# A first strip weighed in split 16-bit operands, and attention's result brought into SBUF during the experts

## The chip, the core and the metric

The kernel runs on one core of a Trainium2 chip. A core has five engines that run their own instruction streams and meet by semaphores: TensorE (matrix products, written to PSUM), VectorE, ScalarE, GpSimd and SyncE (SP), which issues most of the DMAs. The metric is the device time of one execution in microseconds (us), the median of several runs.

## The reference, cut to what matters

The input x is (8, 128, 56, 56): batch, channels, rows, columns. First comes a residual neighbourhood attention, then a residual mixture of experts.

```python
qkv = (layernorm_over_channels(x) @ qkv_w.T)          # 16 heads of 8
# each pixel attends to the 7x7 window around it, clipped at the borders
l = einsum('bhijd,bhijd->bhij', q * 8**-0.5, kac) + bias_i[:, :, bj]
attn = softmax(stack of the 49 logits)
out = sum over the window of attn[..., t, None] * vac
x = x + out @ proj_w.T + proj_b
t = tokens(x)                                          # 25088 tokens of 128
probs = softmax(layernorm(t) @ W_router)               # 8 experts
topk_p, topk_i = top_k(probs, 2); topk_p /= topk_p.sum()
h = relu(t_n @ W1[e] + b1[e]); y = h @ W2[e] + b2[e]   # 128 -> 512 -> 128
t = t + sum over e of combine[:, e] * y
```

All inputs and outputs are fp32.

## The kernel before

The program has two blocks. The first one does the attention and the routing. An image is cut into 14 strips of 4 rows; two strips are a pair, and there are 56 pairs. A strip has 14 tiles of 4x4 pixels, taken two at a time: 7 units in a strip, 14 in a pair, numbered m = 0 to 13. The loop `pairs` (first block) calls each engine's `body(I, J, par)`; pair I is normalised and projected to q, k and v while pair J = I - 3 attends and pair J - 2 is routed. The loop over pairs is unrolled by eight, and the steps have fixed places among the 14 units.

For a unit, TensorE computes scores (`scores`, L511): 128 rows are 8 heads by 16 pixels, 100 columns the keys of a 10x10 window. Scores are already split: q and k are held as a 16-bit high part (bfloat16) and a 16-bit rest (float16), and three products are summed. VectorE adds the position bias and takes the row maximum in one instruction (`add_bias`, L678), ScalarE takes the exponential from `sc` into `pr` (`exps`, L1061). Three units later (`L_T` = 3) TensorE transposes the probabilities (`transposes`, L520) and ScalarE copies them from PSUM into `pt` (`t_evict`, L1069), which has two buffers. Four units later (`L_V` = 4) TensorE multiplies them by the values (`weigh`, L533): four fp32 products with the 100x128 probabilities as the stationary operand and 65 columns of `vwin`, 64 values and a column of ones that gives the sum. VectorE divides and picks each row's own head (`sums`, `own_head`, `pick`, L690 to L708) with a lag of `L_P` = 5, GpSimd makes the 16-bit rest of that result (`split_l`, L962) with `L_H` = 6, and TensorE folds the heads of a whole strip (`fold_heads`, L546) with `L_F` = 7. Products `weigh` and `pick` alternate between two PSUM banks, so that `weigh` waits for the `pick` two units before.

The projected values of a pair go from PSUM by two ScalarE copies into `vrow` and by a DMA (`store_v`, L321) to the DRAM tensor `v_pix`; `windows` (L343, L346) brings the 10x10 windows of a strip back into `vwin`, 12 DMAs for each strip. `spread_q` (L331) spreads a pair's q over the heads with 16 DMAs. All of these are on SP's queue, in the order that `body` of the sync engine writes: the stores of the pair before, the next x, the second strip's windows, the spread of the next q, the next first strip's windows, and last the store of v. GpSimd also issues the scatters of the routed rows (`scatter`, L930, eight per pair at the units that `SCATTERS` lists).

The second block runs the experts over 105 tiles of 512 rows (`moe_tiles`) and then adds up the two rows of each token (`out_tiles`, 56 tiles of 448 tokens). For an expert tile SP loads the rows transposed (L1224) and their gates and places (L1227). In the combination SP loads y0, y1 and xo, the attention's result for the tile (`fetch`, L1241 and L1243), four tiles ahead (`ZR` = 4); VectorE adds y0 and y1 (`add_rows`, L1343), TensorE transposes the sum (L1297), VectorE adds xo (`add_x1`, L1350) into one of two `oo` buffers, and ScalarE's queue stores it (L1394). `add_x1` waits until the store from its buffer two tiles before has landed.

## Time and profile before

| | us |
|---|---|
| median of three runs (3026.31 to 3032.82) | 3026.8 |
| the profiled execution, its own time | 3022.68 |
| its span, from the first to the last instruction | 3020.9 |
| TensorE busy in the span | 2688.8 (89%) |
| VectorE busy | 2269.4 (75%) |
| ScalarE busy | 2114.3 (70%) |
| GpSimd busy | 1583.9 (52%) |

The attention's first matrix products of the steady loop run from about 130 us, its last ones end near 2225 us, the experts' first transposed rows are fetched at 2266 us, and the combination's first loads are issued at 2862 us. In the profile PE is TensorE's products, PEld its weight loads, DVE VectorE, ACT ScalarE, POOL GpSimd, SPq and ACTq the queues of DMA issues. An fp32 product appears as two instructions. `x12` after a line of the timeline means twelve instructions in a row, the time being that of the whole group. PEclk is the granted TensorE clock as a share of full speed.

### The profile page before, as it was taken

Reading aid. Unit: us, or ns where it says so; the run is one execution under the profiler, and the core shown is the slowest. Engines: PE = TensorE matmul, PEld = TensorE weight load, DVE = VectorE, ACT = ScalarE, POOL = GpSimd, SP = SyncE. Lnnn points to the kernel's source line nnn. Section 1 sums busy time; section 2 is a strip of 40 time slices with the busy share of each in tenths; the row PEclk is TensorE's granted clock in tenths of the full one; section 3 lists DMA queues with packets and bytes.
Section 4 is the critical chain, followed back from the end, with each engine's and each line's share of the span. In section 5 each row is a group of like instructions: output and inputs, shape, how many; then the busy total and the mean of one; then the engine's idle time right before and its main releaser. Section 6 shows DMA issues by size and latency. Waiting matters only on the chain. (4 is left out here: it accounts for less than half of the span.)

```text
span 3020.9 us, 112796 instructions
## 1 busy us (share of the span) xinstructions
PE 2688.8 (89%) x31346; PEld 2395.9 (79%) x31451; DVE 2269.4 (75%) x12559; ACT 2114.3 (70%) x5724; POOL 1583.9 (52%) x2025
## 2 busy tenths in 40 slices
PE   4789999999999999999999999999939999999733
PEld 2789999899989998999899989999936766776522
DVE  2668888788878887888788868888857888888655
ACT  1567878787878886887787868888847777777500
POOL 2135555455545554555455545555565777777600
PEclk9999999999999999999999999999969999999855
DMA  2665666555546664656566645566645444444399
GB/s 48 153 122 124 129 124 123 112 122 127 126 102 130 124 124 102 130 128 124 101 127 128 129 99 124 125 125 129 132 91 105 97 94 97 97 94 97 101 323 322
DMA packets 714047, 378.50 MB, mean 125 GB/s; under 512 B 422528, under 2 KB 669984, under 8 KB 713504
## 3 DMA queue, kind: packets, MB, share of 16 engines
q1 hardware_dynamic: 660704, 235.97, 40.3%
q10 hardware_dynamic: 24192, 81.67, 9.5%
q0 software_dynamic: 28608, 54.48, 6.1%
q8 instruction: 235, 3.85, 0.6%
q14 instruction: 308, 2.52, 0.3%
HBM read 233.43 MB, written 98.11 MB: 110 GB/s over the span
## 5 line engine op out<-in xcount | busy, mean ns | idle before, releaser
L1061 ACT ACTIVATE pr<-sc,nmx 128x100 f32<-128x100 f32 x3136 | 923.9, 369 | 61.9 <-DVE nmx L678 60.9
L962 POOL TENSOR_TENSOR oml<-om 128x256 f16<-128x256 f32 x784 | 479.6, 612 | 907.3 <-DVE om L708 890.4
L533 PE MATMUL bank<-vwin,pt 100*128 100x65 f32 x6272 | 806.2, 272 | 36.3 <-DVE om L708 28.1
L678 DVE CUSTOM_DVE_ANT_0 sc<-bank,near 128x100 f32<-128x100 f32 x3136 | 633.5, 257 | 253.7 <-PE bank L511 207.8
L533 PEld LDWEIGHTS bank<-vwin,pt 100*128 100x128 f32 x6272 | 773.4, 194 | 54.3 <-ACT pt L1069 39.5
L511 PE MATMUL bank<-kimg,held 128*128 (+2 forms) x9408 | 628.2, 216 | 40.9 <-issue 22.9
L511 PEld LDWEIGHTS bank<-kimg,held 128*128 128x128 bf16 (+1 forms) x9408 | 561.3, 100 | 88.3 <-issue 56.7
L1069 ACT ACTIVATE pt<-bank 100x512 f32<-100x512 f32 x784 | 460.6, 587 | 223.5 <-PE bank L520 208.8
L1367 POOL DMA_INDIRECT yrows<-ye,meta x420 | 449.2, 1070 | 154.6 <-issue 109.8
L930 POOL DMA_INDIRECT xrows<-rows,idx x448 | 433.9, 969 | 114.9 <-issue 75.5
L520 PE MATMUL bank<-cst_sb,pr 128*100 128x128 f32 x3136 | 477.1, 275 | 0.0
L1385 ACT ACTIVATE hf<-bank,b_sb 128x512 f32<-128x512 f32 x420 | 294.3, 701 | 167.5 <-PE bank L1263 167.5
L708 DVE TENSOR_TENSOR om<-bank,orec 128x128 f32<-128x128 f32 x1568 | 382.3, 285 | 32.0
L1314 DVE TENSOR_TENSOR hl<-hf,hh 128x512 bf16<-128x512 f32 x420 | 290.4, 692 | 103.1 <-ACT hh L1385 92.7
L1263 PE MATMUL bank<-xT,held 128*128 128x512 bf16 x1156 | 268.1, 381 | 70.8 <-DMA xT<-xrows 42.2
L520 PEld LDWEIGHTS bank<-cst_sb,pr 128*100 128x100 f32 x3136 | 316.3, 129 | 0.2
L1277 PE MATMUL bank<-held,hh 128*128 x3360 | 292.6, 219 | 0.0
L1277 PE MATMUL bank<-held,hl 128*128 x1680 | 286.8, 219 | 0.0
L1277 PEld LDWEIGHTS bank<-held,hh 128*128 128x128 bf16 x3360 | 262.6, 98 | 24.6 <-issue 0.3
L1263 PEld LDWEIGHTS bank<-xT,held 128*128 x1260 | 115.4, 98 | 190.3 <-issue 65.1
L678 DVE DVE_READ_ACCUMULATOR2_ANT nmx<- 128x1 f32 x3136 | 258.5, 82 | 2.8 <-issue 0.5
L1385 ACT ACTIVATE hh<-bank,b_sb 128x512 bf16<-128x512 f32 x315 | 219.4, 697 | 0.0
(133 smaller groups left out, 3366.8 us busy)
## 6 DMA issues: line engine op xcount, KB each, us to landing
vwin<-v_pix SPq DMA_DIRECT2D x1120, 60.5 KB
near<-bias_rows ACTq DMA_DIRECT2D x112, 600.0 KB, 4.7
y<-yrows SPq DMA_DIRECT2D x112, 224.0 KB, 4.3
held<-qring SPq DMA_DIRECT2D x896, 14.0 KB
v_pix<-vrow SPq DMA_DIRECT2D x56, 225.8 KB
xin<-in_x SPq DMA_DIRECT2D x56, 224.0 KB
xres<-in_x SPq DMA_DIRECT2D x112, 112.0 KB
x<-xres SPq DMA_DIRECT2D x112, 112.0 KB
```

What stands on the lines that cost most here:

```text
L511: mm = pe.matmul(ps_s[m % 2][:, 2 * t + blk, :], a_, b_, start=n == 0, stop=n == 2)
L520: mm = pe.transpose(ps_t[m % 2][0:NKEY, k * 128:(k + 1) * 128], pr[:, ring(m, par), k, :], ident)
L533: mm = pe.matmul(ps_av[m % 2][:, 2 * t + blk, :], pt[:, m % 2, 2 * t + blk, :], vwin[:, st, 2 * u + t, 64 * blk:64 * blk + 65], start=True ...
L678: i = v.tensor_tensor_reduce(out=sc[:, ring(m, par), k, :], in0=ps_s[m % 2][:, k, :], in1=near[:, st, ct, k, :], scale=-1.0, scalar=-MASKE ...
L930: g.indirect_dma_start(out=xrows, out_offset=bass.IndirectOffsetOnAxis(ap=idx[:, par, j, n:n + 1], axis=0), in_=rowsi[:, par, j, n, :], in ...
L962: g.tensor_tensor(oml[:, st, u], om[:, st, u], om_h[:, st, u], ALU.subtract).then_inc(s["oml_done"], 1)
L1061: i = a.activation(pr[:, r, k, :], sc[:, r, k, :], ACT.Exp, bias=nmx[:, r, k:k + 1], scale=-1.0)
L1069: i = a.activation(pt[:, m % 2].rearrange("p a q -> p (a q)"), ps_t[m % 2][0:NKEY, :], ACT.Copy)
L1263: mm = pe.matmul(ps_h[f][:, :], a_[:, w], xT[:, r % XR, part, :], start=n == 0, stop=n == 2)
L1277: mm = pe.matmul(o[:, g * C:(g + 1) * C], a_[:, slot, tok], b_[:, w], start=f == 0 and g == 0 and n == 0, stop=f == FC - 1 and g == 3 and ...
L1367: g.indirect_dma_start(out=yrows, out_offset=bass.IndirectOffsetOnAxis(ap=meta[:, r, q, 1:2].bitcast(U32), axis=0), in_=ye[:, r % XR, q, : ...
L1385: j = a.activation(h[:, slot], ps_h[f][:, :], ACT.Relu, bias=b1_sb[:, bass.ds(e * FC + f, 1)])
```

## The change

It has three parts.

First, in the first strip of each pair (units 0 to 6) the weighing works on split operands. `vcut` holds v as a bfloat16 high half and a float16 rest: ScalarE now makes four copies instead of two (fp32 `vrow`, bfloat16 high half), VectorE a new step `a_v_l` at unit 12 the rest, and SP stores both tensors (`v_pix` and the new `v_cut`); the first strip's windows come from `v_cut`. Of the transposed probabilities the upper 16 bits of each fp32 word are the high part; GpSimd makes the rest with a new instruction `split_t` into `pl`. Each product of the first strip becomes three 16-bit products. The second strip stays in fp32. `L_V`, `L_P`, `L_H` and `L_F` grow by one; `weigh` of the first strip waits for GpSimd's split.

Second, some steps move. The exponential is written in place into `sc`, so that `add_bias` waits for the transposes of the unit four before. `true_gap` of the routing moves from VectorE to GpSimd's `root`. The scatters move to units 0 to 3 and 10 to 13.

Third, the attention's result x1 is brought into SBUF as a whole during the experts: one 224 KB load per expert tile for the first eight tiles and four for every eight tiles after that, into three places (a new tile, a part of `held` and `stage1`). The combination then loads y0 and y1 alone, in eight buffers instead of four, which share memory with the experts' hidden tiles; its loop is written out.

```diff
-ZR = 4
+ZR = 8
-L_T, L_V, L_P, L_H, L_F = 3, 4, 5, 6, 7
+L_T, L_V, L_P, L_H, L_F = 3, 5, 6, 7, 8
-V_DMAS = 16
+V_DMAS = 32
...
                     sp.dma_start(dst, vrow[:]).then_inc(s["v_store"], 16)
+                    dst = bass.AP(v_cut.tensor, I * (PAIR * VW), [[VW, HALF], [HALF * VW, NROW], [1, VW]])
+                    sp.dma_start(dst, vcut[:]).then_inc(s["v_store"], 16)
...
-                    pe.wait_ge(s["th_done"], n + 1)
+                    if st == 0:
+                        pe.wait_ge(s["t_out"], UNITS * J + u + 1)
+                    else:
+                        pe.wait_ge(s["th_done"], n + 1)
...
+                            if st == 0:
+                                p_h, p_l = pt_h[:, m % 2, 2 * t + blk, :], pl[:, m % 2, 2 * t + blk, :]
+                                v_h, v_l = vwin_h[:, 2 * u + t, cols], vwin_l[:, 2 * u + t, cols]
+                                for k, (a_, b_) in enumerate(((p_h, v_h), (p_h, v_l), (p_l, v_h))):
+                                    mm = pe.matmul(at_, a_, b_, start=k == 0, stop=k == 2)
...
+                def a_v_l(I):
+                    v.wait_ge(s["v_h"], I + 1)
+                    for blk in range(2):
+                        cols = slice(65 * blk, 65 * blk + 64)
+                        i = v.tensor_tensor(vcut_l[:, :, cols],
+                                            ps_a[0:HALF, :].rearrange("p (n c) -> p n c", n=NROW)[:, :, 64 * blk:64 * blk + 64],
+                                            vcut_h[:, :, cols], ALU.subtract)
+                    i.then_inc(s["v_out"], 1)
...
-                        v.wait_ge(s["exp_done"], n - RING + 1)
+                        v.wait_ge(s["t_done"], n - RING + 1)
...
-                LATE_STEPS = {9: a_q_l, 10: a_k_l}
+                LATE_STEPS = {9: a_q_l, 10: a_k_l, 12: a_v_l}
...
-                SCATTERS = {0: (0, 0), 2: (0, 1), 3: (0, 2), 5: (0, 3), 6: (1, 0), 9: (1, 1), 10: (1, 2), 12: (1, 3)}
+                SCATTERS = {0: (0, 0), 1: (0, 1), 2: (0, 2), 3: (0, 3), 10: (1, 0), 11: (1, 1), 12: (1, 2), 13: (1, 3)}
...
+                def split_t(J, m, par):
+                    n = UPP * J + m
+                    g.wait_ge(s["th_done"], n + 1)
+                    g.tensor_tensor(pl[:, m % 2], pt[:, m % 2], pt_h[:, m % 2], ALU.subtract).then_inc(s["t_out"], 1)
...
                                 split_l(*back(J, m, par, L_H))
+                            if L_T <= m < L_T + UNITS:
+                                split_t(*back(J, m, par, L_T))
...
+                def bring_x1(i, r):
+                    trips = NT // MR - 1
+                    if isinstance(i, int):
+                        if i < MR:
+                            sp.dma_start(stage1[:, i * TOK:(i + 1) * TOK], x1[:, (4 * trips + i) * TOK:(4 * trips + i + 1) * TOK])\
+                                .then_inc(s["z_home"], 16)
+                        return
+                    trip = (i - r) * (TOK // MR) - TOK
+                    if r in (1, 3, 5):
+                        at_ = trip * 3 + (r // 2) * TOK
+                        sp.dma_start(xo[:, bass.ds(at_, TOK)], x1[:, bass.ds(at_, TOK)]).then_inc(s["z_home"], 16)
+                    elif r == 7:
+                        sp.dma_start(more_x[:, bass.ds(trip, TOK)], x1[:, bass.ds(trip + 3 * trips * TOK, TOK)])\
+                            .then_inc(s["z_home"], 16)
...
-                    if not early(c, ZR):
-                        sp.dma_start(xo[:, r, :], x1[:, bass.ds(c * TOK, TOK)]).then_inc(s[f"z_x{r}"], 16)
```

## Rows read from the trace of the kernel before

**Rows 1.** Busy time of each engine in a stretch of attention, experts and combination.
```profile
core 0: us, PE busy (x) PEld busy (x) DVE busy (x) ACT busy (x) POOL busy (x), PEclk, DMA share, GB/s
400.00:2100.00 1700.00, 1639.75 (x19843) 1545.76 (x19841) 1334.84 (x9279) 1326.49 (x3966) 884.71 (x1249) 0.98 0.58 121
2320.00:2640.00 320.00, 302.87 (x3428) 223.91 (x3485) 256.72 (x408) 241.19 (x408) 249.26 (x233) 1.00 0.45 96
2875.00:3021.00 146.00, 52.35 (x208) 34.39 (x208) 86.64 (x105) 0.00 (x0) 0.00 (x0) 0.50 1.01 324
```

**Rows 2.** Timeline of TensorE in one pair: start, us, line, operation, count, idle before.
```profile
1201.55 0.91 PE L511 MATMUL bank<-kimg,held 128*128 x12
1202.29 0.60 PE L520 MATMUL bank<-cst_sb,pr 128*100 128x128 f32 x4
1202.73 1.00 PE L533 MATMUL bank<-vwin,pt 100*128 100x65 f32 x8
1203.57 0.80 PE L511 MATMUL bank<-kimg,held 128*128 x12
1204.20 0.60 PE L520 MATMUL bank<-cst_sb,pr 128*100 128x128 f32 x4
...
1213.71 0.79 PE L511 MATMUL bank<-kimg,held 128*128 x12
...
1232.30 0.80 PE L511 MATMUL bank<-kimg,held 128*128 x12
...
1235.07 1.08 PE L485 MATMUL bank<-qkv_w_sb,xn 128*112 128x128 f32 x8
...
1238.77 0.84 PE L511 MATMUL bank<-kimg,held 128*128 x12
```

**Rows 3.** Timeline of TensorE, first and last of 28 folds of a strip.
```profile
1200.62 0.17 PE L546 MATMUL bank<-fold_b,om 128*128 128x16 bf16 x1
...
1201.31 0.17 PE L546 MATMUL bank<-fold_b,oml 128*128 128x16 bf16 x1
```

**Rows 4.** Timeline of VectorE in the same pair.
```profile
1214.68 0.26 DVE L678 CUSTOM_DVE_ANT_0 sc<-bank,near 128x100 f32<-128x100 f32 x1 [0.69 <-PE bank L511]
...
1220.02 0.26 DVE L678 CUSTOM_DVE_ANT_0 sc<-bank,near 128x100 f32<-128x100 f32 x1 [0.52 <-PE bank L511]
...
1228.40 0.70 DVE L656 TENSOR_TENSOR qring<-bank,qring 128x224 f32 x2 [0.37 <-ACT qring L1017]
...
1231.83 0.62 DVE L664 TENSOR_TENSOR kimg<-bank,kimg 128x448 f32 x1 [1.17 <-ACT kimg L1024]
...
1234.82 0.26 DVE L678 CUSTOM_DVE_ANT_0 sc<-bank,near 128x100 f32<-128x100 f32 x1
...
1236.91 0.26 DVE L678 CUSTOM_DVE_ANT_0 sc<-bank,near 128x100 f32<-128x100 f32 x1 [0.44 <-PE bank L511]
```

**Rows 5.** Timeline of ScalarE, the two copies of v in the same pair.
```profile
1236.28 0.66 ACT L1033 ACTIVATE vrow<-bank 112x256 f32<-112x256 f32 x2 [1.12 <-PE bank L485]
```

**Rows 6.** GpSimd's and VectorE's timeline at one moment; groups by line: GpSimd's longer subtraction.
```profile
1227.06 0.61 POOL L962 TENSOR_TENSOR oml<-om 128x256 f16<-128x256 f32 x1 [0.70 <-DVE om L708]
...
1227.09 0.66 DVE L750 TENSOR_TENSOR hot<-tab,atf 112x64 bf16<-112x64 f32 x1
...
L935 POOL TENSOR_TENSOR rows<-xnf,rows 112x512 bf16<-112x512 f32 x56 | 65.2, 1164 | 0.1
```

**Rows 7.** Timeline of SP in the same pair, the sixteen spreads of q.
```profile
1218.11 13.88 SPq L331 DMA_DIRECT2D held<-qring x16
```

**Rows 8.** Chain of waits in the combination: start, us, what.
```profile
2928.35 4.30 DMA out<-oo
...
2933.96 4.07 DMA out<-oo
...
3014.84 1.90 DMA out<-oo
```

**Rows 9.** Groups by line in the combination, 2875 to 3021 us.
```profile
L1350 DVE TENSOR_TENSOR oo<-bank,xo 128x448 f32<-128x448 f32 x53 | 50.8, 958 | 23.4 <-DMA out<-oo 23.4
L1343 DVE TENSOR_TENSOR ys<-y 112x512 f32<-112x512 f32 x52 | 36.0, 692 | 35.2 <-DMA xo<-x 35.2
```

More of the change, by code:

```diff
@@ L743, in rank @@
                     i.then_inc(s["r_top"], 1)
+                    if not early(c, 1):
+                        v.wait_ge(s["r_gapr"], c)
                     v.tensor_tensor(gap[:], top[:, :, 1], top[:, :, 0], ALU.subtract).then_inc(s["r_gap"], 1)
@@ L780, in shares @@
                                     ALU.mult).then_inc(s["r_gate"], 1)
-                R_STEPS = {5: (moments,), 6: (spreads, choose), 7: (rank,), 9: (pick_two,), 11: (true_gap, places), 13: (shares,)}
+                R_STEPS = {5: (moments,), 6: (spreads, choose), 7: (rank,), 9: (pick_two,), 11: (places,), 13: (shares,)}
                 def bias_tables():
@@ L918, in root @@
                     g.tensor_tensor(nmr[:, par], nm[:], rs[:, par], ALU.mult).then_inc(s["r_nmr"], 1)
+                    g.wait_ge(s["r_gap"], c + 1)
+                    if not early(c, 1):
+                        g.wait_ge(s["r_eg"], 2 * c)
+                    g.tensor_tensor(gapr[:], gap[:], rs[:, par], ALU.mult).then_inc(s["r_gapr"], 1)
                 def scatter(c, par, j, n):
@@ L1030, in a_v @@
                     else:
[L1031 removed]
+                        a.wait_ge(s["v_store"], V_DMAS * I)
                     for blk in range(2):
[L1033 to L1036 removed]
+                        for to in (vrow, vcut_h):
+                            i = a.activation(to[:, :, 65 * blk:65 * blk + 64],
+                                             ps_a[0:HALF, :].rearrange("p (n c) -> p n c", n=NROW)[:, :, 64 * blk:64 * blk + 64],
+                                             ACT.Copy)
+                    i.then_inc(s["v_h"], 1)
                 def near_bias(J, st):
@@ L1171, in build, with x1_chunk @@
         meta = sb("meta", [128, MR, 4, 2])
-        hf = sb("hf", [128, HRING, T])
-        hh = sb("hh", [128, HRING, T], BF16)
-        hl = sb("hl", [128, HRING, T], BF16)
+        work = sb("work", [128, 2, HRING * T])
+        hf = work[:, 0].rearrange("p (r t) -> p r t", t=T)
+        hh, hl = (work[:, 1].bitcast(BF16)[:, k * HRING * T:(k + 1) * HRING * T].rearrange("p (r t) -> p r t", t=T) for k in range(2))
         ye = sb("ye", [128, XR, 4, C])
-        y0 = sb("y0", [HALF, ZR, QT, C])
-        y1 = sb("y1", [HALF, ZR, QT, C])
+        y0, y1 = (work[0:HALF, k].rearrange("p (r n c) -> p r n c", r=ZR, c=C) for k in range(2))
         ys = sb("ys", [HALF, 2, QT, C])
-        xo = sb("xo", [C, ZR, TOK])
+        assert CT == 4 * (NT // MR - 1) + MR
+        xo = sb("xo", [C, 3 * (NT // MR - 1) * TOK])
+        more_x = held[:, 2 * E * FF:2 * E * FF + (NT // MR - 1) * TOK]
+        homes = ((xo[:], 3 * (NT // MR - 1)), (more_x, NT // MR - 1), (stage1[:], MR))
+        def x1_chunk(c):
+            for home, room in homes:
+                if c < room:
+                    return home[:, c * TOK:(c + 1) * TOK]
+                c -= room
         oo = sb("oo", [C, 2, TOK])
@@ L1185, in build @@
             m_x0 m_x1 m_x2 m_x3 m_meta0 m_meta1 m_meta2 m_meta3 m_meta4 m_meta5 m_meta6 m_meta7 m_hpre m_hf m_hh m_hl m_y m_ye m_sc0 m_sc1 m_sc2 m_sc3
-            z_x0 z_x1 z_x2 z_x3 z_sum z_t z_out z_store0 z_store1""".split()
+            z_home z_x0 z_x1 z_x2 z_x3 z_x4 z_x5 z_x6 z_x7 z_sum z_t z_out z_store0 z_store1""".split()
         for n in c_names:
@@ L1202, in out_tiles @@
             def out_tiles(eng, body):
-                for c in range(ZR):
-                    body(c, c)
-                with eng.Fori(ZR, CT - ZR + 1, ZR) as c:
-                    for r in range(ZR):
-                        body(c + r, r)
+                for c in range(CT):
+                    body(c, c % ZR)
             assert CT % ZR == 0
@@ L1228, in moe @@
                         .then_inc(s[f"m_meta{r}"], 16)
+                    bring_x1(i, r)
+                def bring_x1(i, r):
[12 more added lines that the diff above has]
+                            .then_inc(s["z_home"], 16)
                 moe_tiles(sp, moe)
-                for r in range(ZR):
-                    sp.dma_start(xo[:, r, :], x1[:, r * TOK:(r + 1) * TOK]).then_inc(s[f"z_x{r}"], 16)
+                sp.wait_ge(s["z_home"], 16 * CT)
                 for r in range(XR):
@@ L1351, in add_x1 @@
                                     bank[6 + par][:, 0:TOK].rearrange("c (n p) -> c n p", n=QT),
-                                    xo[:, r].rearrange("c (p n) -> c n p", n=QT), ALU.add).then_inc(s["z_out"], 1)
+                                    x1_chunk(c).rearrange("c (p n) -> c n p", n=QT), ALU.add).then_inc(s["z_out"], 1)
                 def combine(c, r):
```

43 lines of the change are left out of this document (23 added, 20 removed).

## The prediction

> **What bounds the kernel now.** I read the page first, then the busy time by stage, then one pair of strips engine by engine in the order of time, and last the chain of waits of the end. The stages show three different limits [rows 1]. In the attention (400 to 2100 us shown) TensorE is busy 96% of the time at full clock, VectorE 79%, ScalarE 78%, GpSimd 52%, and the DMA engines 58%. In the experts TensorE is busy 95% and the DMA engines only 45%. In the combination no engine is: VectorE 59%, DMA engines 101%.
>
> A pair takes 37.2 us in the attention: 1201.55 to 1238.77 between two starts of its first unit [rows 2]. TensorE's time for one of its 14 units is 0.63 us of scores (1203.57 to 1204.20), 0.44 of transposes (1202.29 to 1202.73) and 0.84 of weighing (1202.73 to 1203.57), 1.91 together. I call unit 0's stretch on an engine slot 0, and so on. VectorE starts a unit 0.97 us after TensorE does (1213.71 and 1214.68) and needs 1.65 for one (1234.82 to 1236.91 less the 0.44 that it idled) [rows 2, 4]. So VectorE is close behind: from the start of unit 5 to that of unit 12 it takes 20.14 us (1214.68 to 1234.82), of which it waits 0.52, 0.37 and 1.17, leaving 18.08 of work [rows 4]. TensorE is the bound, with VectorE one step from being it.
>
> In the combination the chain of waits repeats every two tiles: a store of 4.1 to 4.3 us, a VectorE sum of 0.96 [rows 9], some 0.35 to issue the next store [rows 8]. Two result buffers alternate, so a tile takes half of that: 32 tiles between the stores at 2928.35 and 3014.84 are 2.70 us each. VectorE also waits 35.2 us in this window for the residual (xo) [rows 9].
>
> **Weighing of the first strip.** Per unit four fp32 products (8 passes, 0.84 us) become twelve 16-bit ones with 65 columns. The 16-bit scores, with 100 columns, take 0.63/12 = 52 ns each [rows 2]; the 16-bit folds, with 16 columns, 27 steps from 1200.62 to 1201.31, 25.6 ns each [rows 3]. On the line between them 65 columns are 41 ns, twelve 0.49 us: 0.35 saved per unit, 2.45 per pair if TensorE alone counted. Bounds: 12 x 25.6 ns = 0.31 and the scores' 0.63; no row shows 16-bit weights of only 100 rows, so I keep 0.84 as the far end (no gain).
>
> **What VectorE then allows.** Those seven weighings lie in TensorE's slots 5 to 11, the very slots in which VectorE has 18.08 us of work. TensorE took 18.6 us for them (1213.71 to 1232.30) [rows 2]; less 2.45 it would need 16.1. So VectorE becomes the limit in that half, and only there does the 2.45 not arrive. I close the loop over one pair, following whoever is last. (a) VectorE, unit 5 to unit 12, without those waits: 18.08; one small product (true gap) goes to GpSimd, which makes it about 17.9. (b) Slot 12 gains the low half of v: two subtractions of 256 elements, about 0.35 each, and a wait for ScalarE, which now makes four copies where it made two in 0.66 [rows 5]. Copies begin 1.21 us after TensorE's v product begins (1235.07, 1236.28) [rows 2, 5]. That product follows a weighing of 0.84 that is released by VectorE's preceding unit, about 0.5 before VectorE begins unit 12; so copies start 1.55 after VectorE's unit 12, four take 1.2, and VectorE, ready at 1.65, waits some 1.15. Unit 12, wait, subtractions and unit 13 up to its result: 1.65 + 1.15 + 0.7 + 1.65 + 0.1 of signalling = 5.25. (c) TensorE, released by that result: a weighing 0.84 and the fold 0.72 (28 x 25.6 ns), now at the end of slot 0 and not of slot 13; then slots 1 to 4 as before, 10.14 (1203.57 to 1213.71), the projection inside them one slot later. (d) 0.97 until VectorE starts unit 5. Sum 17.9 + 5.25 + 1.56 + 10.14 + 0.97 = 35.8 us.
>
> To that comes what the split on GpSimd does to VectorE's ops that read two SBUF tiles. The one-hot product began at 1227.09 beside a GpSimd subtraction begun at 1227.06, and both ended at 1227.7 [rows 6]: 0.66 us for 64 elements. GpSimd's new instruction has 512 elements per partition, as L935 has, 1.16 us instead of 0.61, and one of them (unit 6) is due in the slot of this product. It costs between 0 and 1.16 - 0.61 = 0.55; I take 0.55, giving 36.4. Against 37.2 that is 0.8 per pair, 56 pairs 45 us. One more slot of lag lengthens the drain by about 2 (a unit of 1.91). Attention: -43 us. Bounds: 0, and the whole 2.45 with TensorE's own idle time now, 4% of 37.2 or 1.5 us, of which I let a third go: about 3 per pair or -170.
>
> **Steps cost at nothing, and their cover.** GpSimd is busy 52% of 37.2 us, 19.3 [rows 1]; seven splits of 1.16 add 8.1, 27.4 of 36.4. In slots 3 to 9 it has 7 x (0.61 + 1.16) = 12.4 us of the two subtractions in half a pair, 18.2; scatters are moved out of slots 5, 6 and 9 to 1, 11 and 13, and the rest of the room holds the roots. A weighing comes two slots after its transposes, so one late split costs nothing. ScalarE's eviction now waits for the weighing two units older in the same slot, with the exponentials behind it; these are needed three slots later. SP issues one more store per pair. SP's queue starts the second strip's windows a slot (about 2 us) later, and the 16 spreads of q (13.9 us of issue, the last issued by 1232.0) behind it [rows 7]; they are needed at 1238.77, almost 7 us later, of which the landing takes a part; 2 of the later start and the 0.8 by which the pair shortens leave some 4 for it. In-place exponentials: TensorE's order already puts those transposes before the scores that reuse the slot. The DMA engines have 42% to spare for the 226 KB of the second v.
>
> **x1 during the experts.** 56 loads of 224 KB, 12.8 MB: at the combination's 324 GB/s [rows 1] 40 us if nothing hid them. The experts' DMA engines are 55% idle, 176 us of the 320 shown alone, and TensorE is the bound, so I take 0. The two weight tiles whose space is reused are dead by then.
>
> **Combination.** Per tile three transfers of 224 KB remain of four. The period is (1.31 + store)/2, with 1.31 = 5.61 - 4.30 from the chain [rows 8]; the last store but two, with no load in flight, landed in 1.90. By volume, 3/4 of 2.70 is 2.02. Bounds of a tile: VectorE's 0.69 + 0.96 = 1.65 [rows 9], and 2.70 (the store as slow as now). I take a store of 2.9, between 1.90 and 4.1, nearer to neither, which gives 2.10 and agrees with the volume. 55 tiles x 0.6 = -33 us.
>
> At the start of the stage 16 loads of y are queued at once, where it was 8; a store shares the DMA engines with them, as it does now. The Trainium skill, "DMA: Bandwidth & Descriptors", section "Queues, rings and completion order", has each DMA engine alternate between the queues that have work, a packet at a time. The 4.1 us against 1.90 agree with it; by it alone stores would stay at 4.1 us for as long as loads are queued, which is rival C.
>
> **Sum.** The profiled execution took 3022.7 us (span 3020.9). -43 and -33 give 2947. The median of the runs shown is 4.1 above it, so I predict 2951 us.
>
> **Rivals.**
> (A, 54%) As above. Own range 2915 to 2985.
> (P, 8%) VectorE's small products of two SBUF tiles meet a split more often than once: one further meeting in full is 1.16 less the 0.61 that such an op may wait now, about 0.6 us per pair in the half where VectorE is the limit, 34 us: 2985. For: the pair of rows that end together [rows 6], and GpSimd's subtractions growing from 8.5 to 16.7 us per pair. Against: most of VectorE's ops read one tile from PSUM, and one at 1227.09 is the only long one here. The Trainium skill, "SBUF — State Buffer", section "Who interferes with whom", has a VectorE op with two SBUF inputs and a GpSimd op that reads SBUF exclude each other for the whole instruction, whoever is second waiting; the rows agree with it.
> (B, 10%) 16-bit weights of 100 rows don't load as fast as those of 128: weighing stays near 0.84, the attention gives nothing. Only -33: 2994. For: no such row. Against: the score and fold rows, of the same types and the same stride.
> (C, 12%) Stores stay at 4.1 us behind the deeper y queue: only the attention's -43: 2984. For: 4.1 to 4.3 throughout. Against: 1.90 as soon as loads cease, and a tile would then ask 672 KB of engines that move 896 KB in that time now.
> (D, 4%) VectorE isn't the limit that I make it, because its work closes up: some 2.2 us of the 3 per pair arrive. -120 and -33: 2874.
> (E, 9%) Slower: GpSimd's queue. It executes in order a fold split, a weight split, and scatters or roots; where that is late, TensorE's weighing waits for the split, with the next unit's scores queued behind it, and VectorE and ScalarE behind those. Up to 17.9 - 16.1 = 1.8 us per pair of such waits fall into TensorE's new idle time; 7 splits reach that at 0.26 us each above 1.16, the pair's 0.8 is gone at 0.37 and the combination's 33 us (0.6 per pair) at 0.46. So it decides from 1.62 us per split; at 1.75, 7 x 0.59 - 1.8 = 2.3 per pair, less 0.8, is +86, less 33 about +55: 3082. For: its in-order queue and a strided half as input. Against: 0.61 us for 256 elements with the same strided half is half of 1.16.
> (F, 3%) Gains and losses cancel.
>
> About 0.2% (6 us) is what a measurement of this kernel can tell from no change. Faster 0.87, same 0.04, slower 0.09. The range that should hold 8 of 10 takes in A, P, B and C with some width: 2900 to 3005.
>
> **What would show it.** Right: twelve L533-type products in about 0.5 us in slots 5 to 11; pairs of 36.2 to 36.8 us with VectorE over 85% busy and its wait for scores (sc) largely gone; a new VectorE wait of about 1 us for the v copies; the one-hot product near 1.2 us; experts unchanged within 3 us; combination tiles of 2.1 us with stores near 3. Wrong: TensorE waiting for the split (pl) would be E; the 12 products over 0.75 us B; tiles of 2.6 C; pairs under 35 us D.

## The result: 1% slower, and the profile after

The changed kernel takes 3062.2 us, median of 3 runs (3058.0 to 3063.6), against 3026.8: 1.0106 times the kernel before [1.0076, 1.0136]. In a second comparison of five rounds (e1 below) it was 1.0114 [1.0085, 1.0144]. I had forecast 2951 us in a range of 2900 to 3005; the forecast was wrong in size and in sign. The profiled span is 3056.0 us, 35.1 more than before. Busy time by stage in the kernel after, in the columns of [rows 1]:

```profile
400.00:2100.00 1700.00, 1520.02 (x20827) 1390.05 (x20825) 1366.02 (x9203) 1351.09 (x4011) 1183.66 (x1586) 0.97 0.58 126
2320.00:2640.00 320.00, 304.11 (x3429) 224.27 (x3486) 257.03 (x408) 242.27 (x409) 240.69 (x225) 1.00 0.53 121
2910.00:3056.00 146.00, 56.45 (x224) 37.04 (x224) 86.03 (x112) 0.00 (x0) 0.00 (x0) 0.50 0.86 264
```

In the attention TensorE is down from 96% busy to 89%, VectorE is at 80% and GpSimd up from 52% to 70%. TensorE has less to do and waits more; the stage is not shorter. The experts are as before, with more on the DMA engines. In the combination the DMA engines now have room.

Where the 35 us arise, from the starts of VectorE's units and of the loads of y: the first unit of the first pair is 2.7 us later; from there to the last unit of the last pair 2142.7 us instead of 2102.9 (+39.8); from there to the first load of y 664.0 instead of 660.2 (+3.8); from that load to the end 147.4 instead of 158.5 (-11.1). So the attention lost some 40 us where I had -43, and the combination gained 11 where I had -33.

TensorE's weighing in a pair after (start, us, line, operation, count):

```profile
1200.71 0.23 PE L550 MATMUL bank<-vwin,pt 100*128 100x65 bf16 x2
1200.77 0.19 PE L550 MATMUL bank<-vwin,pl 100*128 100x65 bf16 x1
...
1201.05 0.19 PE L550 MATMUL bank<-vwin,pl 100*128 100x65 bf16 x1
1201.08 0.60 PE L520 MATMUL bank<-kimg,held 128*128 x9
```

Twelve products go from 1200.71 to 1201.08: 0.37 us, less than my 0.49 and than half of the 0.84 of [rows 2]. TensorE's own gain is larger than forecast, 0.47 x 7 = 3.3 us per pair, and the pair is longer all the same.

To see who takes it I set the starts of VectorE's 14 units in a pair side by side, medians over the pairs 3 to 51 in which the clock does not fall (us from one unit to the next; e10, e14 and e16 are experiments below). A wait that stands in another slot from pair to pair is in no median, so the sums lie below the median pair of the table under "Experiments":

```
slot      0    1    2    3    4    5    6    7    8    9    10   11   12   13   sum
before   1.81 3.12 1.85 2.66 2.35 2.61 2.67 2.82 2.46 3.68 3.37 2.45 2.10 3.04 36.99
after    2.16 2.71 2.28 2.66 2.35 2.78 2.28 2.82 2.10 4.20 2.72 2.38 3.45 2.28 37.17
e16      2.16 2.71 2.28 2.66 2.35 2.78 2.28 2.82 2.10 3.59 2.88 2.38 3.45 2.28 36.72
e10      1.76 2.80 2.28 2.66 2.35 2.78 2.28 2.82 2.10 4.20 2.72 2.38 2.17 2.81 36.10
e14      1.56 2.98 2.28 2.66 2.35 2.78 2.28 2.82 2.10 3.09 3.38 1.57 2.98 3.33 36.15
```

Slots 6, 8 and 10 gain 1.4 us, 9 and 12 give 1.9 back, the others together gain 0.3. What stands in those two, and VectorE's wait for ScalarE's copy of k that is left, in the timelines of VectorE and GpSimd in one pair after:

```profile
1208.96 1.04 POOL L991 TENSOR_TENSOR pl<-pt 100x512 f16<-100x512 f32 x1
1209.39 1.21 DVE L779 CAST atf<-at 112x8 f32<-112x8 uint32 x1
1209.95 0.62 POOL L997 TENSOR_TENSOR oml<-om 128x256 f16<-128x256 f32 x1
1210.63 0.23 DVE L781 TENSOR_TENSOR hot<-tab,atf 112x64 bf16<-112x64 f32 x1
...
1214.20 0.62 DVE L684 TENSOR_TENSOR kimg<-bank,kimg 128x448 f32 x1 [0.53 <-ACT kimg L1061]
...
1219.89 0.76 DVE L690 TENSOR_TENSOR vcut<-bank,vcut 112x256 f16<-112x256 f32 x2 [1.12 <-ACT vcut L1071]
```

In slot 9 a cast of eight values takes 1.21 us: it begins beside GpSimd's split and ends with GpSimd's next op. The one-hot product after it, 0.66 in [rows 6], is 0.23 now, so the slot's work grows by 0.62. In slot 12 are the low half of v and 1.12 us of waiting ahead of it. SP's queue in the same pairs, which answers to [rows 7]:

```profile
1204.07 14.52 SPq L340 DMA_DIRECT2D held<-qring  x16
...
1220.72 4.59 SPq L352 DMA_DIRECT2D vwin<-v_cut  x10
...
1234.25 5.04 SPq L352 DMA_DIRECT2D vwin<-v_pix  x10
1239.46 1.82 SPq L355 DMA_DIRECT2D vwin<-v_pix  x2
```

The next spreads stand behind twelve windows of the second strip, which wait for TensorE's weighing in slot 4 (slot 3 before). SP's wait for it between 400 us and 2070 or 2100 us, before, after and in e9, where it is gone (us in total, times, longest):

```profile
SPq L339 <- PE bank L533: 69.8, 39, 2.1
```

```profile
SPq L348 <- PE bank L552: 81.3, 38, 2.7
```

```profile
SPq L348 <- PE bank L554: 0.3, 1, 0.3
```

The wait is not much longer, but it ends later: the windows start 11.4 us after VectorE's first unit of the pair (median), 8.4 before. From the last landing of a spread to VectorE's first unit of the pair that needs it there were 6.1 us in the median before and 2.7 after; some 1.75 is the least seen, when TensorE waits for it. So the room went from 4.3 us to 0.9, and in many pairs to nothing: in 31 of the pairs 4 to 51 TensorE's first scores begin 0.5 to 0.7 us after that landing and TensorE has idled 0.3 to 1.8 us, 25 us in all. Before and in e9 there is no such pair.

Behind the four longest of these waits (1.3 to 1.8 us) the clock fell, behind the other 27 it did not. One of the four, in TensorE's timeline and in windows around it (columns as above; the third number from the end is the granted clock):

```profile
1720.78 1.00 PE L552 MATMUL bank<-vwin,pt 100*128 100x65 f32 x8
1723.56 1.22 PE L520 MATMUL bank<-kimg,held 128*128 x12 [1.77 <-DMA held<-qring]
...
1725.42 1.81 PE L552 MATMUL bank<-vwin,pt 100*128 100x65 f32 x8
```

```profile
1720.00:1723.00 3.00, 1.78 (x23) 1.64 (x20) 1.85 (x13) 2.93 (x11) 2.58 (x3) 1.00 0.38 91
1723.00:1726.00 3.00, 2.44 (x20) 2.42 (x20) 1.78 (x10) 1.28 (x5) 1.92 (x5) 0.59 0.81 220
1726.00:1729.00 3.00, 3.00 (x48) 3.00 (x48) 1.05 (x8) 1.67 (x6) 1.63 (x3) 0.50 0.74 156
1729.00:1732.00 3.00, 3.00 (x21) 2.52 (x20) 1.75 (x13) 1.78 (x3) 0.90 (x2) 0.77 0.65 139
1732.00:1735.00 3.00, 3.00 (x39) 2.91 (x37) 2.46 (x15) 2.50 (x8) 1.24 (x2) 1.00 0.90 251
```

From 2.4 GHz (1.00) to 1.2 (0.50) and back after some 7 us; four fp32 products take 1.81 in place of 1.00. In the attention before there are 6 such stretches, 75 us in all, one at the start and five where the loop over eight pairs turns; after, 14 and 136.

The combination's chain of waits after, which answers to [rows 8] (start, us, what):

```profile
2961.60 3.70 DMA out<-oo
2966.37 3.99 DMA out<-oo
2971.43 3.83 DMA out<-oo
2976.33 4.17 DMA out<-oo
```

The same chain, a store every two tiles, with 3.9 us in place of 4.2: a tile takes 2.5.

### The profile page after: what moved, and what is told of

Read it like the earlier page. It is cut to its first block and busy times, and to the rows that moved or that the text cites. A ratio compares the mean times of both kernels' runs of the same rounds, so it can differ in the third digit from the quotient of the medians.

```text
span 3056.0 us, 116413 instructions
## 1 busy us (share of the span) xinstructions
PE 2571.6 (84%) x32914; PEld 2230.1 (73%) x33019; DVE 2324.3 (76%) x12617; ACT 2163.4 (71%) x5836; POOL 1977.5 (65%) x2473
## 5 line engine op out<-in xcount | busy, mean ns | idle before, releaser
L1099 ACT ACTIVATE sc<-sc,nmx 128x100 f32<-128x100 f32 x3136 | 921.6, 369 | 46.1 <-DVE nmx L707 45.5
L1443 ACT ACTIVATE work<-bank,b_sb 128x512 f32<-128x512 f32 (+1 forms) x735 | 436.5, 699 | 168.6 <-PE bank L1319 167.3
L991 POOL TENSOR_TENSOR pl<-pt 100x512 f16<-100x512 f32 x392 | 407.3, 1039 | 218.9 <-ACT pt L1107 218.2
L529 PE MATMUL bank<-cst_sb,sc 128*100 128x128 f32 x3136 | 484.6, 278 | 0.0
L552 PE MATMUL bank<-vwin,pt 100*128 100x65 f32 x3136 | 420.7, 279 | 49.8 <-DVE om L737 38.2
L552 PEld LDWEIGHTS bank<-vwin,pt 100*128 100x128 f32 x3136 | 402.6, 201 | 71.3 <-ACT pt L1107 50.6
L1370 DVE TENSOR_TENSOR work<-work 128x512 bf16<-128x512 f32 x420 | 290.3, 692 | 102.3 <-ACT work L1443 94.2
L529 PEld LDWEIGHTS bank<-cst_sb,sc 128*100 128x100 f32 x3136 | 321.1, 131 | 0.4
L1333 PEld LDWEIGHTS bank<-held,work 128*128 128x128 bf16 x5040 | 290.1, 98 | 24.5
L1333 PE MATMUL bank<-held,work 128*128 x5040 | 298.4, 219 | 0.0
```

The lines of the kernel that those rows point to most:

```text
L529: mm = pe.transpose(ps_t[m % 2][0:NKEY, k * 128:(k + 1) * 128], sc[:, ring(m, par), k, :], ident)
L552: mm = pe.matmul(at_, pt[:, m % 2, 2 * t + blk, :], vwin[:, st, 2 * u + t, cols], start=True, stop=True)
L1099: i = a.activation(sc[:, r, k, :], sc[:, r, k, :], ACT.Exp, bias=nmx[:, r, k:k + 1], scale=-1.0)
L1333: mm = pe.matmul(o[:, g * C:(g + 1) * C], a_[:, slot, tok], b_[:, w], start=f == 0 and g == 0 and n == 0, stop=f == FC - 1 and g == 3 and ...
L1443: j = a.activation(h[:, slot], ps_h[f][:, :], ACT.Relu, bias=b1_sb[:, bass.ds(e * FC + f, 1)])
```

## Experiments

Ratios are to the kernel before on the same chip, five rounds each, with the 95% interval. e1 to e8 ran on one chip, e9 to e12 on a second and e13 to e16 on a third, so kernels of different groups are compared by their ratios. Per kernel I read from its one profile: undisturbed pairs (pairs 3 to 51 in which the clock doesn't fall: median), pairs with a fall and what those take beyond that median, together, and the time from VectorE's first unit to its last.

```
                                  undisturbed  with a fall   beyond   first to last unit
before                               37.08         10         45.9        2102.9
after                                37.49         18         49.7        2142.7
e2  no low half of v                 36.90         18         66.2        2136.2
e3  no split                         37.34         28         71.8        2150.7
e4  weighing twice                   37.83         23         62.0        2175.3
e9  four spreads first               37.28         12         34.5        2117.8
e10 same, no low half of v           36.38         12         50.3        2080.1
e13 e9, low half of v later          36.84         11         41.9        2101.3
e14 e13, one-hot step later          36.43         14         42.5        2076.3
e15 e10, weighing twice              36.56         16         74.7        2117.2
e16 e9, no split                     37.03         17         53.9        2115.2
```

The first three pairs took 111 to 125 us in profiles of one and the same attention (before, e11, e12); differences of 10 us in the start are put down to nothing here. The profiled execution of e9 took 17 us less than the median of its runs, that of e16 12 us less and that of e15 10 us more, so a few falls more or less between two rows show nothing.

**First four: each suspect alone.**

> The changed kernel as it is, as the reference for the three beside it: 1.0106 times the kernel before. From its first trace: a pair of strips of 37.2 us where nothing disturbs it (37.0 before), 14 stretches at half TensorE clock in the attention, 136 us of them (6 and 75 before).

Measured (e1): 1.0114 [1.0085, 1.0144]; 37.5 us, 15 stretches at half clock, 126 us.

```diff
-                LATE_STEPS = {9: a_q_l, 10: a_k_l, 12: a_v_l}
+                LATE_STEPS = {9: a_q_l, 10: a_k_l}
```

> Left out: the two VectorE subtractions per pair that make the low half of v, and VectorE's wait for ScalarE's copies ahead of them (the low half is zero; ScalarE's four copies, the second v tensor and all twelve products stay). Theory (VectorE is the limit in the second half of a pair, and the low half of v stands in its path with 0.84 us of work and 1.11 of waiting): unit 12 to 13 falls from 3.45 us back to about 2.1, a pair from 37.2 to 36.0 or below, 55 pairs about -65 us and fewer falls of the clock: near 2990 us, ratio to the kernel before 0.985 to 0.992. Rival (VectorE's wait is slack, GpSimd's split or TensorE's order is the limit): the pair stays over 37 us and the ratio within 0.003 of the changed kernel's.

Measured (e2): 1.0062 [1.0044, 1.0080], some 15 us of the 65. Neither theory: slot 12 fell from 3.45 to 2.17, as it should, but slot 13 rose from 2.28 to 3.08, the undisturbed pair fell by 0.59 alone, the pairs with a fall took 16 us more, and TensorE's waits for DMAs grew. After, then e2 (400 to 2100 us; engine, line, waited for; us in total, times, longest):

```profile
PE bank L520 <- DMA held<-qring: 8.1, 10, 1.8
PE bank L575 <- DMA xt<-x: 6.5, 10, 1.1
```

```profile
PE bank L520 <- DMA held<-qring: 17.5, 15, 2.7
PE bank L575 <- DMA xt<-x: 17.4, 18, 2.5
```

Both come from SP's queue (`xt` is the attention's result, loaded for the routing). That a second limit stands right behind VectorE is put to the test in e10.

```diff
-                            if L_T <= m < L_T + UNITS:
-                                split_t(*back(J, m, par, L_T))
```

> Left out: GpSimd's split of the transposed weights (pl is zero from the start on; TensorE's weighing waits for ScalarE's eviction alone; all twelve products stay). Theory (GpSimd's part is only what its instructions do to VectorE's SBUF ops): VectorE's cast of the expert numbers falls from 1.21 back to 0.16 us, the one-hot product may return to 0.66, net -0.6 us per pair, 55 pairs about -35 us, with some more from fewer falls of the clock: ratio 0.995 to 1.002. Rival (the split is late for TensorE, my rival E): weighing comes a whole 1.04 us earlier per unit and the pair falls by more than 1.5 us, ratio below 0.985. Second rival (the lock costs nothing): ratio within 0.003 of the changed kernel's.

Measured (e3): 1.0101 [1.0080, 1.0121]. Slot 9 fell from 4.20 to 3.59, the 0.6 that I expected; slot 4 rose from 2.35 to 2.97, and 28 pairs had a fall of the clock. By the total the second rival, by the slots the theory, with the gain taken back at once.

```diff
-   for k, (a_, b_) in enumerate(((p_h, v_h), (p_h, v_l), (p_l, v_h))):
-       mm = pe.matmul(at_, a_, b_, start=k == 0, stop=k == 2)
+   for k, (a_, b_) in enumerate(2 * ((p_h, v_h), (p_h, v_l), (p_l, v_h))):
+       mm = pe.matmul(at_, a_, b_, start=k % 3 == 0, stop=k % 3 == 2)
```

> Added: the first strip's twelve 16-bit products are issued twice into the same place (the second set starts the sum anew, so nothing else changes): 0.74 us of TensorE per unit instead of 0.37, nearly the 0.84 of the kernel before. Theory (TensorE's saving lies in its idle time, and the only thing that it brings is a clock that falls more often, since TensorE waits more): the undisturbed pair stays at 37.2 to 37.4 us, the number of stretches at half clock falls from 14 towards 6 to 9, and the whole is the changed kernel's -5 to -25 us. Rival 1 (the saving is on the path): +0.37 x 7 per pair, 55 pairs, up to +140 us. Rival 2 (the falls have nothing to do with TensorE's waiting): 12 or more stretches remain and the time stays within 5 us of the changed kernel's or goes above.

Measured (e4): 1.0168 [1.0138, 1.0198], 16 us above e1. My theory is wrong: 17 stretches stay, although TensorE is busier; the shorter weighing does not make them. The +140 of rival 1 are wrong too: issuing twice costs an eighth of it. What came is rival 2.

**Next four: SP's order, at first in the wrong place.**

```diff
-                    windows(J, 1, tail and J == PAIRS - 1)
                     if more:
                         spread_q(J + 1, 1 - par)
+                    windows(J, 1, tail and J == PAIRS - 1)
```

> One edit to the changed kernel: on SP's queue the 16 spreads of the next pair's q go ahead of the second strip's 12 window loads (which wait for TensorE's weighing in slot 4) and not behind them. Theory (with one more slot of lag those windows wait 2.7 us longer, the spreads behind them land late, TensorE's first scores of a pair wait for them, and right behind such a wait the clock falls): from the last landing to VectorE's first unit of a pair the median goes from 2.7 us (its floor is about 1.75; 6.1 in the kernel before) to over 8, the falls beyond the loop's own five or six go, the median pair from 37.7 to about 37.2, and the attention loses 20 to 30 us: ratio to the kernel before 1.000 to 1.005. Rival (the falls come from TensorE's own waits for VectorE, whatever SP does): 12 or more falls stay and the ratio stays within 0.003 of 1.011.

> The same edit with the low half of v left out as well (no VectorE subtractions, no wait for ScalarE's copies; the half is zero). Theory (two limits close together: VectorE's chain at 37.2 us per pair and SP's queue just below; each alone hides the gain of easing the other): now the 1.2 us that the subtractions cost arrive, pairs of 35.8 to 36.3 us, the whole 60 to 80 us below the spread-first kernel, ratio 0.975 to 0.985. Rival (a third limit, ScalarE or the loads of x1 for the router, stands at the same place): pairs over 36.7 us and less than 30 us below the spread-first kernel.

> The kernel before with the same edit on SP's queue. Theory (there the spreads land 4.3 us ahead of the floor, so nothing waits for them): within 6 us of the kernel before, ratio 0.998 to 1.002. Rival (the new order is better by itself, for example at the loop's turn or in the start, and so proves nothing of the change): ratio under 0.996.

Measured (e5, e6, e7): 1.0620 [1.0596, 1.0644], 1.0486 [1.0452, 1.0519] and 1.0457 [1.0433, 1.0481]. All three miss by far. I had overlooked that SP waits ahead of the spreads as well, for VectorE's residual of the first strip; the spreads begin only behind that, and now the windows are late. SP's longest wait in e7 and TensorE's in e5:

```profile
SPq L358 <- DVE xres L718: 253.2, 38, 13.2
```

```profile
PE bank L552 <- DMA vwin<-v_pix: 97.3, 37, 4.4
```

They still show something: TensorE waits in most pairs (2.6 us in the mean in e5), and the clock falls in most pairs (35 stretches in e7, 46 in e5). Even the kernel before has no room on SP's queue for 14 us in the wrong place. e6 is 41 us below e5, of the 60 to 80 that I expected.

```diff
-                LATE_STEPS = {9: a_q_l, 10: a_k_l, 12: a_v_l}
+                LATE_STEPS = {9: a_q_l, 10: a_k_l, 13: a_v_l}
```

> The spread-first kernel with VectorE's low half of v moved from slot 12 to the end of slot 13, so that VectorE does unit 13 while ScalarE copies; nothing is left out. Theory (1.1 us of the 3.45 of slot 12 are a wait that another unit can cover): pairs of 36.0 to 36.6 us, 35 to 60 us below the spread-first kernel, ratio 0.982 to 0.992. Rival (the subtractions are then late for TensorE's mean in slot 1, which needs their bank, and for the store of v): pairs of 37 us or more, ratio within 0.004 of the spread-first kernel's.

Measured (e8): 1.0537 [1.0517, 1.0558], 25 us below e5 and not 35 to 60, but on top of late windows; it is done again in e13.

**Then: SP's queue eased in the right place, and the combination.**

```diff
+                    if more:
+                        spread_q(J + 1, 1 - par, range(4))
                     windows(J, 1, tail and J == PAIRS - 1)
                     if more:
-                        spread_q(J + 1, 1 - par)
+                        spread_q(J + 1, 1 - par, range(4, HEADS))
```

> One edit to the changed kernel: of the 16 spreads of the next pair's q, four go ahead of the second strip's window loads on SP's queue, into the 2.1 us that SP idles there; twelve stay behind. Theory (the spreads land 0.9 us ahead of the latest that does no harm, in the median, and in every third pair not at all; a late one stops TensorE and then its clock falls): the last spread lands some 2 us earlier, the slack to VectorE's first unit goes from 2.7 to 4.5 us, the stretches at half clock from 14 or 15 to about 6 to 8, the median pair to 37.2, and the whole 15 to 25 us below the changed kernel: ratio to the kernel before 1.003 to 1.007. Rival (TensorE's own waits for VectorE make the falls): 12 or more falls stay, ratio 1.009 or more. What would put the case out of court: second-strip windows that come too late, as with all 16 ahead.

Measured (e9): 1.0048 [1.0026, 1.0070], some 20 us below the changed kernel. The room grew from 0.9 to 3.1 us, SP's wait for TensorE's weighing went from 81.3 us to 0.3, and no scores waited for a spread. The theory holds for the time and the room. For the falls it holds in part: 11 stretches (95 us) are more than the 6 to 8 that I gave, and four of them follow a wait of TensorE's weighing for VectorE's `pick` (0.85 to 0.93 us), which is the rival's mechanism. The profiled execution is also the shortest of twelve (3031 us at a granted clock of 0.946 over the whole span, where their medians are 3048 and 0.939; e1's are 3069 and 0.937). The 25 us of waits for spreads that went are about the size of the gain; how much the falls add to it is open.

> The same edit with the low half of v left out (no VectorE subtractions, no wait for ScalarE's copies ahead of them; the half is zero). Theory (two limits at the same place, VectorE's chain and SP's queue): both eased, the pair falls to 36.0 to 36.5 us and the whole to a ratio of 0.980 to 0.990. Rival (with VectorE eased, SP's queue still binds, since it is nearly full): pairs of 36.7 to 37 us with many falls, ratio 0.998 to 1.004.

Measured (e10): 0.9860 [0.9836, 0.9884], as the theory has it. Alone the low half of v was worth 0.5% and the order 0.7%; together they are worth 2.5%. Two limits at the same place, each hiding the other.

```diff
-ZR = 4
+ZR = 8
...
-        xo = sb("xo", [C, ZR, TOK])
+        xo = sb("xo", [C, 3 * (NT // MR - 1) * TOK])
...
+                    bring_x1(i, r)
```

> The kernel before with the second part of the change alone: attention's result brought into SBUF during the experts, two arrays for y of eight places, combination without its loads. Theory (a tile takes (1.31 us + store)/2, two result buffers alternating, and the store only went from 4.2 to 3.8 us): 2.5 us per tile, -11 us, the experts unchanged within 3 us; ratio 0.995 to 0.998. Rival 1 (my prediction): 2.1 per tile, -33, ratio 0.989. Rival 2 (part of the 12.8 MB is paid in the experts): ratio 1.000 or more.

Measured (e11): 0.9963 [0.9941, 0.9984]; 2.46 us per tile, and 661.8 us from the last unit of the attention to the first load of y, where it was 660.2: the 12.8 MB cost nothing that can be seen. The theory holds.

```diff
-        oo = sb("oo", [C, 2, TOK])
+        oo = sb("oo", [C, 4, TOK])
...
-                    if not early(c, 2):
-                        v.wait_ge(s[f"z_store{par}"], 16 * (c // 2))
+                    if not early(c, 4):
+                        v.wait_ge(s[f"z_store{r % 4}"], 16 * (c // 4))
```

> The kernel of the run above with four result buffers in place of two, and nothing else. Theory (the store's latency is the bound, not the bytes): a store may take four tiles, so the tile falls to what the bytes ask, 672 KB at the 332 GB/s of the combination before, 2.0 us, 55 tiles x 0.5 = -27 us against the run above; ratio to the kernel before 0.985 to 0.989. Rival (the DMA engines are the bound already and a store just waits its turn): less than 6 us below the run above, stores that take twice as long.

Measured (e12): 0.9829 [0.9803, 0.9856], 41 us below e11 where I had 27; 1.84 us per tile, and 110.0 us from the first load of y to the end where e11 has 144.8. The combination in e12, and its first two groups by line:

```profile
2880.00:2986.00 106.00, 56.47 (x224) 37.05 (x224) 86.25 (x111) 0.00 (x0) 0.00 (x0) 0.50 1.00 356
```

```profile
L1361 DVE TENSOR_TENSOR ys<-work 112x512 f32<-112x512 f32 x55 | 38.0, 691 | 9.6 <-DMA work<-yrows 8.8
L1370 DVE TENSOR_TENSOR oo<-bank,xo 128x448 f32<-128x448 f32 x36 | 34.7, 965 | 6.0 <-DMA out<-oo 3.4 <-PE bank L1315 2.3
```

VectorE's waits for stores are nearly gone (23.4 in [rows 9]). With two buffers the latency of a store was the bound, not the bytes. Now the DMA engines are busy all the time and move 356 GB/s, and VectorE's 0.69 + 0.96 fill 1.65 of the 1.84 us; which of the two is the limit was not tried.

**Last: what makes up the cost, with as much as possible kept.**

The edits of e9, e8 and e12 together:

> Nothing left out: the changed kernel with three edits, four of the q spreads ahead of the second strip's windows, VectorE's low half of v at the end of slot 13 in place of slot 12, and four result buffers in the combination. Theory (of the 1.08 us per pair that the low half of v was seen to cost with SP's queue eased, the wait for ScalarE's copies can be covered by unit 13, the 0.84 us of work can't): pairs of 36.4 to 36.8 us, -25 to -45 us in the attention against the four-first kernel, and -27 us by the buffers: ratio to the kernel before 0.978 to 0.988. Rival (the later store of v makes the first strip's windows late, or TensorE's mean waits for the bank): pairs of 37.2 us or more and new falls of the clock, ratio 0.990 or more.

Measured (e13): 0.9840 [0.9813, 0.9866], inside the range, by the buffers' larger gain: undisturbed pairs are 36.84 in place of e9's 37.28, a little over the 36.4 to 36.8, and the attention is 16 us shorter where I had 25 to 45. So the wait is 0.4 of the 0.9 us that the low half costs (e9 to e10), the work the rest.

```diff
-                R_STEPS = {... 9: (pick_two,), 11: (places,), 13: (shares,)}
+                R_STEPS = {... 10: (pick_two,), 12: (places,), 13: (shares,)}
-                R_STEPS = {4: r_turn, 5: r_logits, 10: r_positions}
+                R_STEPS = {4: r_turn, 5: r_logits, 11: r_positions}
```

> The run above with the router's one-hot step moved from slot 9 to 10 (TensorE's positions to 11, VectorE's places to 12), past GpSimd's seven splits; nothing left out. Theory (beside a split VectorE's cast of 8 values waits 1.05 us): the cast falls from 1.21 to about 0.16 us, pairs 0.3 to 0.6 us shorter than in the run above, -15 to -30 us. Rival (the wait just moves to another op, or the slot that takes the step becomes the long one): pairs within 0.2 us of the run above.

Measured (e14): 0.9766 [0.9740, 0.9791], 2955 us, with nothing left out: faster than both kernels, and than e12, which has the combination's part alone. The cast by its line, durations in ns (least, median, most): before, after, e14.

```profile
L748 DVE CAST atf<-at x56: 159/159/198, 198.4 to 2226.8; 112x8 f32<-112x8 uint32 x56
```

```profile
L779 DVE CAST atf<-at x56: 160/1210/1241, 210.2 to 2271.3; 112x8 f32<-112x8 uint32 x56
```

```profile
L781 DVE CAST atf<-at x56: 159/161/171, 210.3 to 2204.5; 112x8 f32<-112x8 uint32 x56
```

The cast is what it was, the pair 0.41 us shorter than in e13, the whole 22 us.

> The four-first kernel without VectorE's low half of v, in which pairs took 36.1 us, with the first strip's twelve products issued twice, 0.74 us of TensorE per unit in place of 0.37 (the low half of v is zero). Theory (VectorE is the limit in slots 5 to 13, and TensorE's shorter weighing lies in its idle time): pairs of 36.1 to 36.4 us, ratio 0.986 to 0.993. Rival (with VectorE eased TensorE's saving is what makes the 36.1): pairs of 37 us or more, ratio 0.998 or more.

Measured (e15): 0.9986 [0.9965, 1.0008], 38 us above e10. By the total the rival; by the undisturbed pair, 36.56 against 36.38, rather the theory. In the profile, the longest of twelve executions, 16 pairs have a fall (74.7 us beyond the median, against 12 and 50.3). TensorE also idles 19 us there in fifteen waits in slots 8 to 10 that end on nothing that the profile shows; e10 has none of them, and four of the falls follow the longest (2.1 to 2.7 us). So issuing the products twice brought more than their work, and what TensorE's shorter weighing is worth stays open.

> The four-first kernel without GpSimd's split of the weights (pl is zero; weighing waits for ScalarE's eviction alone). In the first such run, with the spreads late, VectorE's slot 9 became 0.6 us shorter and slot 4 as much longer. Theory (that was SP's queue taking back what the split gave): now the 0.6 us arrive, pairs of 36.4 to 36.7 us, ratio 0.992 to 0.997. Rival (the split costs nothing on the path): pairs of 37.1 us, ratio 1.003 or more.

Measured (e16): 1.0058 [1.0036, 1.0081], within the error of e9. By the total the rival. Slot 9 is 3.59 and the slots add up to 36.72, which the theory nearly has, but the undisturbed pair is 37.03 (37.28 in e9) and 17 pairs have a fall in place of 12. Nine of its 16 stretches follow a wait of 0.85 to 0.94 us of TensorE's weighing for VectorE's `pick` in slot 13. Such a wait stands in nearly every pair here and in e9, and in three pairs of e10, which leaves the low half of v out; why more of them end in a fall here is open. Leaving the split out and moving the cast away from it (e14) take the same wait away; only the second paid.

Not run by themselves: the exponentials in place, the moved scatters, the true gap on GpSimd and the longer lag.

## Why the prediction was wrong

Three steps failed. The first is one of those costed at nothing: "2 of the later start and the 0.8 by which the pair shortens leave some 4 for it". I had counted the room from the issue of the last spread, 7 us; the landing takes 1.7 and TensorE's first scores another 1.75 up to VectorE, so that 4.3 were there [rows 7]. The change took 3.4 of them: the window loads ahead start 3.0 us later, not 2 (they wait for a weighing that is one slot later, and slot 3 is 2.7 us long), and windows and spreads take 0.4 us longer to issue. e9 prices it at 0.7% (20 us), and e2 and e10 show that with it little of a gain on VectorE arrives.

The second, and the largest, is term (a) of the loop, "VectorE, unit 5 to unit 12, without those waits". The work there was right: I had 17.9 + 0.55 = 18.45 us, and VectorE worked 18.43 in the median (18.08 before), waits over 0.15 us taken off. But the waits did not vanish. 0.53 us for ScalarE's copy of k (1.17 in [rows 4]) and some 0.3 for TensorE's scores are left, and slots 5 to 11 took 19.28. Terms (b) to (d) came to 17.89 us where I had 17.92. So the waits that I put at nothing in (a), 0.83 us per pair or 46 us in 55 pairs, take away the whole gain of 0.8. Why the copy of k still comes late was not tried.

The third is the store of the combination: 2.9 us assumed "between 1.90 and 4.1, nearer to neither", 3.9 measured. A quarter fewer bytes hardly shortened it. Rival C had the number; whether it is the loads queued ahead that keep a store long was not tried. The chain's own formula, (1.31 + store)/2, gives 2.6 us with it, and 2.5 came out: 22 of the 33 us are missing.

Of the some 110 us between forecast and result (a) is 46 and the store 22. The rest is smaller and partly SP's: 16 us by which undisturbed pairs are longer than the 37.17 of the slots (37.49), some 15 in the first and last three pairs, 7 ahead of the first unit and behind the last, 4 in the pairs with a fall. The falls are many more, but what pairs with a fall take beyond the others is nearly the same (49.7 us against 45.9); why the loop's turns cost less now was not tried.

What held: twelve products are shorter than forecast (0.37), so rival B is out; x1 during the experts is free (e11); the wait for the copies of v is 1.12 where I had 1.15. The split beside VectorE adds 0.6 us of work in slot 9 where I had 0.55, though at another instruction, a cast that reads one tile and not a product of two; leaving the split out shortens the slots by 0.45 together (e16). That is near rival P, which had a second meeting of this kind, but in addition to the first. The Trainium skill, "SBUF — State Buffer", section "Who interferes with whom", lists copies and casts among the VectorE ops that can take the port it shares with GpSimd; I had looked only at its rule for ops with two SBUF inputs. The trace agrees: 0.16 us alone, 1.21 beside a split. Rival E, the split late for TensorE, is out as a price: TensorE's waits for it are 0.7 us per pair (37.9 us in all), but without it only slots 9 and 10 change (e16).

## What to carry to other kernels

When an engine is to be relieved, work out not only who is next but how much room every serial queue has to its next deadline, from landing to first use; here the next engine and the DMA queue lay within 1 us of each other per 37, and easing one alone gave 0.5 or 0.7%, both together 2.5%. Where a transfer's latency recurs in the chain through two alternating buffers, add buffers before taking bytes away: four result buffers gave 41 us (35 of them in the combination's own length), a quarter fewer bytes 11. A wait that an engine has today is not gone because another engine gets faster: ask of each what ends it. And before small VectorE ops get a long GpSimd neighbour, look at each of them that only moves or converts SBUF data.

## What the runs showed of the hardware that I had not expected

- A VectorE cast of 8 values per partition takes 0.16 us, and 1.21 beside GpSimd's split of 1.04 and the subtraction behind it; one slot later, past the splits, or without the splits it is 0.16 again (e14, e16).
- Nearly every pair after has TensorE waits of 1.38 and 0.46 us with the clock at 2.4 GHz. Of the 14 stretches at 1.2 GHz two lie at the start, five at the loop's turns behind waits of 2.9 to 3.7 us, four behind a late spread (1.3 to 1.8 us), two behind a weighing that waited 0.93 us for VectorE's `pick`, and one behind a late load of `xt` (1.4 us). In the last seven the clock was at 1.2 GHz 1.5 to 3.3 us after that wait began, for 3 to 10 us. Such waits also passed without a fall: in e9 40 of 44 for the `pick`, of up to 0.95 us. More work for TensorE between the waits did not end the falls (e4); without the waits for spreads there are four in place of the seven (e9). When a wait ends in a fall, no run here shows.
- With 16-bit operands, 100 rows of weights and 65 columns, products follow each other every 31 ns (0.37 us for twelve).
- With two result buffers a store took 3.9 us at 264 GB/s; with four, 5.9 in the median at 356 GB/s, and the stage is faster by a quarter: the longer transfer is the better one when nothing waits for it.
